# Gated power attention: gate rows by DMA into a ring, two decay tiles with the mask on POOL, and other instruction sequences on four engines

## What was changed

The running sums of the gate are transposed as float32, stored to a DRAM tensor, and read back by one DMA for each head that spreads a row of 512 values over 128 partitions, into a ring of four tiles. The two bf16 matmuls of each head and the splitting of log_G in three parts go. ACT makes the decay with four exponentials (of 512, 384, 256 and 128 columns) instead of seven, into one of two decay tiles, and POOL zeroes the blocks above the diagonal with two `affine_select` on each head. The sequences of PE, DVE, ACT and POOL are written anew, with two heads in one pass of the loop: an even head's projection stands between two of the values' matmuls, and DVE's sum of squares between two maxima. `rope`, `turn_qk`, `keep_qk` and `norm_factor` are split in two steps each and `largest` in three, with the same instructions in them. The old loops stand in the listing above and are left out here.

```diff
+                for b in range(B):
+                    sp.wait_ge(row_kept, b + 1)
+                    sp.dma_start(gate_rows[:, b * S:(b + 1) * S], gate_t[:, b * S:(b + 1) * S]).then_inc(gate_stored, 16)
...
+                    act.activation(gate_t[:, b * S:(b + 1) * S], row_ps[b % 2][:, :], ACT.Copy).then_inc(row_kept, 1)
...
-                link(dve.tensor_copy(rest[:, :, :], sums[:, :, :]))
-                for z in range(GATE_PARTS):
-                    part = parts[:, :, z * GATE_PART:z * GATE_PART + KV]
-                    link(dve.tensor_copy(part_b[:, :, :], rest[:, :, :]))
-                    link(dve.tensor_copy(part, part_b[:, :, :]))
-                    link(dve.tensor_tensor(rest[:, :, :], rest[:, :, :], part, ALU.subtract))
...
-                        last = pe.transpose(row_ps[b % 2][:, t * P:(t + 1) * P], parts[:, b * TB + t, :], net.ident[:, :])
+                        last = pe.transpose(row_ps[b % 2][:, t * P:(t + 1) * P], sums[:, b * TB + t, :], net.ident[:, :])
...
-        decay = sb("decay", [P, SCORE_W])
+        gate_row = [sb(f"gate_row{u}", [P, S]) for u in range(GATE_RING)]
+        decay = [sb(f"decay{u}", [P, SCORE_W]) for u in range(2)]
...
-                net.clear_retired(sp)
+                sp.wait_ge(gate_stored, 16 * B)
+                for h in range(heads):
+                    b, g = divmod(h, KV)
+                    c["decay_made"].wait(sp, h + 1 - GATE_RING)
+                    sp.dma_start(gate_row[h % GATE_RING][:, :], gate_rows[g:g + 1, b * S:(b + 1) * S].broadcast_to([P, S])
+                                 ).then_inc(gate_loaded[h % GATE_RING], 16)
+                    if h == GATE_RING - 1:
+                        net.clear_retired(sp)
...
-                        in1=decay[:, at:at + width].unsqueeze(1).broadcast_to([P, RATIO, width]),
+                        in1=decay[h % 2][:, at:at + width].unsqueeze(1).broadcast_to([P, RATIO, width]),
...
+                for h in range(-2, heads + 4, 2):
+                    if there(h - 2):
+                        largest(h - 2, 1)
+                    if there(h - 3):
+                        sum_squares(h - 3)
+                    if there(h - 2):
+                        largest(h - 2, 2)
+                        largest(h - 2, 3)
+                    if there(h):
+                        rope_cos(h)
+                        rope_sin(h)
+                    if there(h - 2):
+                        read_top(h - 2)
+                    if there(h - 1):
+                        weigh(h - 1, "x")
+                    if there(h):
+                        add_qk(h)
+                    if there(h - 2):
+                        divide(h - 2)
+                    if there(h - 1):
+                        weigh(h - 1, "y")
+                        weigh(h - 1, "z")
+                    if there(h - 4):
+                        add_group(h - 4)
+                    if there(h - 1):
+                        largest(h - 1, 1)
+                        largest(h - 1, 2)
+                    if there(h - 2):
+                        sum_squares(h - 2)
+                    if there(h - 1):
+                        largest(h - 1, 3)
                     if there(h + 1):
+                        rope_cos(h + 1)
+                        rope_sin(h + 1)
+                    if there(h - 1):
+                        read_top(h - 1)
+                    if there(h + 1):
+                        add_qk(h + 1)
+                    if there(h):
+                        weigh(h, "x")
+                        weigh(h, "y")
+                    if there(h - 1):
+                        divide(h - 1)
                     if there(h):
                         weigh(h, "z")
...
+                def mask_diagonal(h):
+                    c["decay_made"].wait(pool, h + 1)
+                    rows = decay[h % 2]
+                    for both in (rows[:, 0:2 * S].rearrange("p (z w) -> p z w", z=2)[:, :, 0:P],
+                                 rows[:, SCORE_AT[3]:SCORE_AT[3] + 2 * P].rearrange("p (z w) -> p z w", z=2)):
+                        last = pool.affine_select(out=both, in_=both, compare_op=ALU.is_ge, fill=0.0, base=0,
+                                                  pattern=[[0, 2], [1, P]], channel_multiplier=-1)
+                    c["decay_ready"].by(last)
...
+                for h in range(-2, heads + 3, 2):
+                    if there(h - 3):
+                        normalise(h - 3)
+                    if there(h):
+                        mask_diagonal(h)
+                    if there(h - 2):
+                        add_eps(h - 2)
+                        power(h - 2)
+                    if there(h + 1):
+                        mask_diagonal(h + 1)
+                    if there(h - 2):
+                        normalise(h - 2)
+                    if there(h - 1):
+                        add_eps(h - 1)
+                        power(h - 1)
...
+                def make_decay(h):
                     b, g = divmod(h, KV)
+                    act.wait_ge(gate_loaded[h % GATE_RING], 16 * (h // GATE_RING + 1))
+                    c["weighed_z"].wait(act, h - 1)
                     for i in range(TB):
                         at = block_at(i, i)
+                        last = act.activation(decay[h % 2][:, at:at + (TB - i) * P], gate_row[h % GATE_RING][:, i * P:],
                                               ACT.Exp, bias=neg_gate_all[:, b * TB + i, g:g + 1], scale=0.5)
...
+                for h in range(-6, heads + 0, 2):
+                    if there(h + 1):
+                        square_y(h + 1)
+                    if there(h + 2):
+                        square(h + 2, "z")
+                    if there(h + 4):
+                        keep_v(h + 4)
+                    if there(h + 2):
+                        keep_o(h + 2)
                     if there(h):
+                        keep_y(h)
+                    if there(h + 4):
+                        make_decay(h + 4)
+                    if there(h + 3):
+                        square(h + 3, "x")
                     if there(h + 1):
+                        keep_y(h + 1)
+                    if there(h + 4):
+                        keep_k(h + 4)
+                        keep_q(h + 4)
+                    if there(h + 3):
+                        square(h + 3, "y")
+                        square(h + 3, "z")
+                    if there(h + 2):
+                        square_y(h + 2)
+                    if there(h + 3):
+                        keep_o(h + 3)
+                    if there(h + 5):
+                        make_decay(h + 5)
+                        keep_v(h + 5)
+                    if there(h + 4):
+                        square(h + 4, "x")
+                        square(h + 4, "y")
+                    if there(h + 5):
+                        keep_q(h + 5)
+                        keep_k(h + 5)
...
-                    c["decay_ready"].wait(pe, min(h + 3, heads))
...
                     c["y_copied"].wait(pe, first + OUT_GROUP)
-                    c["y_raw"].wait(pe, min(h, heads))
...
+                for h in range(-2, heads + 4, 2):
                     if there(h):
+                        turn_q(h)
+                    if there(h - 4):
+                        output_group(h - 4)
+                    if there(h + 1):
+                        project(h + 1)
+                    if there(h - 1):
+                        value(h - 1, (0, 1, 3))
+                        turn_top(h - 1)
+                        value(h - 1, (2,))
+                    if there(h):
+                        score(h, "x")
                         score(h, "y")
+                    if there(h - 1):
+                        turn_o(h - 1)
+                    if there(h + 1):
+                        turn_q(h + 1)
+                        turn_k(h + 1)
+                    if there(h):
+                        score(h, "z")
+                    if there(h - 2):
+                        turn_y(h - 2)
+                    if there(h):
+                        value(h, (0, 3, 1))
+                    if there(h + 2):
+                        project(h + 2)
+                    if there(h):
+                        value(h, (2,))
+                        turn_top(h)
+                    if there(h + 1):
+                        score(h + 1, "x")
+                    if there(h):
+                        turn_o(h)
+                    if there(h + 1):
+                        score(h + 1, "y")
+                    if there(h - 1):
+                        turn_y(h - 1)
+                    if there(h + 1):
+                        score(h + 1, "z")
+                    if there(h + 2):
+                        turn_k(h + 2)
```

More of the change, by code:

```diff
@@ L57 @@
 DEN_EPS, HEAD_EPS = 1e-6, 1e-9
-MASKED = -1.0e30
-GATE_PARTS, GATE_PART = 3, 32
-GATE_ROWS = GATE_PARTS * GATE_PART
+GATE_RING = 4
 SCORE_AT = {0: 0, 1: S, 3: S + 3 * P, 2: 2 * S}
@@ L1235, in power_attention @@
```

(170 more changed lines are left out.)

24 lines of the change are left out of this document (3 added, 21 removed).

## What the kernel has to compute

```
s      = einsum('bthd,bshd->bhts', rope(q), rope(k)) / 8
logits = 2 * log(|s| + 1e-30) + log_G[t] - log_G[s]      # log_G: running sum of log_sigmoid(gate)
logits = where(tril, logits, -inf)
a      = exp(logits - max(logits))
y      = (a @ v) / (sum(a) + 1e-6)
y      = (y - mean(y)) / sqrt(var(y) + 1e-9) * ln_w
out    = y.reshape(B, T, 1024) @ w_proj
```

## Baseline

| | before |
|---|---|
| median of 3 runs | 1860.29 us (1856.07 to 1860.47) |
| the profiled execution | 1856.25 us, span 1854.4 us |
| PE, DVE, ACT, POOL busy over the span | 79%, 68%, 58%, 35% |
| attention, the loop over heads | about 865 to 1700 us of the span |
| granted clock of PE in 1000 to 1600 us | 1.00 |

### Profiler output for the unedited kernel

The page is one execution under the profiler, slowest core; times in us unless marked ns, Lnnn a source line. Parts: engine busy times, 40 slices in busy tenths (PEclk is TensorE's granted clock), DMA queues, the critical chain, the costliest instruction groups (busy, mean ns, idle before and its releaser), DMA issues. The chain is left out here.

```text
span 1854.4 us, 29762 instructions
## 1 busy us (share of the span) xinstructions
PE 1470.8 (79%) x9556; PEld 1070.6 (58%) x9556; DVE 1260.0 (68%) x2690; ACT 1073.6 (58%) x2666; POOL 651.0 (35%) x650
## 2 busy tenths in 40 slices
PE   3699648946994237946999999999999999985790
PEld 3599613446994227934556555555555555555790
DVE  5665368566553765553888888888888888875541
ACT  5366456563663334633676667667776667654460
POOL 0387374004863725260112222222212222220526
PEclk8699869976997557956999999999999999995895
DMA  6122421011221232210000000000000000001223
GB/s 207 36 69 75 149 53 26 1 52 35 72 74 47 74 99 59 57 47 1 1 1 1 1 1 1 1 1 1 1 1 1 1 1 1 1 1 46 57 57 91
DMA packets 74792, 69.48 MB, mean 37 GB/s; under 512 B 12192, under 2 KB 66992, under 8 KB 74384
## 3 DMA queue, kind: packets, MB, share of 16 engines
q1 hardware_dynamic: 61456, 40.55, 7.1%
q0 software_dynamic: 13184, 27.03, 6.0%
HBM read 42.63 MB, written 24.90 MB: 36 GB/s over the span
## 5 line engine op out<-in xcount | busy, mean ns | idle before, releaser
L622 POOL DMA_INDIRECT m_xg<-xn_rows,m_row_of x220 | 246.3, 1119 | 399.2 <-POOLq L457 299.4
L666 ACT ACTIVATE m_hid<-m_h_ps,m_wb 128x128 f32<-128x128 f32 x880 | 251.8, 369 | 127.7 <-PE m_h_ps L692 127.1
L640 DVE COPY m_wb<-l_experts 128x1156 f32 x220 | 178.9, 815 | 163.8 <-DVE m_ys L652 150.1
L692 PE MATMUL m_h_ps<-m_xg_t,m_wb 128*128 128x128 f32 x1760 | 239.2, 280 | 0.3
L1573 ACT ACTIVATE pa_a<-pa_a 128x1024 f32<-128x1024 f32 (+1 forms) x192 | 175.6, 915 | 102.5 <-DVE pa_a L1476 100.2
L700 PE MATMUL m_y_ps<-m_wb,m_hid 128*128 128x128 f32 x1760 | 233.7, 276 | 1.4 <-ACT m_hid L666 1.4
L1552 POOL TENSOR_TENSOR pa_y_rstd<-pa_sq_sum,pa_head_eps 128x8 f32<-128x8 f32 x64 | 12.9, 201 | 629.8 <-DVE pa_sq_sum L1516 629.8
L1476 DVE SCALAR_TENSOR_TENSOR pa_a<-pa_s_ps,pa_decay 128x1024 f32<-128x1024 f32 (+1 forms) x192 | 196.9, 1039 | 43.9 <-PE pa_o_ps L1707 25.2
L692 PEld LDWEIGHTS m_h_ps<-m_xg_t,m_wb 128*128 128x128 f32 x1760 | 220.7, 197 | 0.9 <-issue 0.9
L700 PEld LDWEIGHTS m_y_ps<-m_wb,m_hid 128*128 128x128 f32 x1760 | 215.1, 193 | 2.1 <-ACT m_hid L666 2.1
L1692 PE MATMUL pa_s_ps<-pa_q_t,pa_k_t 64*128 64x512 f32 (+3 forms) x1024 | 191.5, 472 | 0.9 <-ACT pa_k_t L1606 0.9
(11 more groups left out here) (272 smaller groups left out, 2819.4 us busy)
## 6 DMA issues: line engine op xcount, KB each, us to landing
y_slots<-m_ys SPq DMA_DIRECT2D x220, 64.0 KB, 1.5
l_experts<-in_l_experts_dram SPq DMA_DIRECT2D x2, 4624.0 KB, 15.4
xn_rows<-m_nm_xn SPq DMA_DIRECT2D x24, 256.0 KB, 2.3
m_xg<-xn_rows,m_row_of POOLq DMA_INDIRECT x220
stream<-in_x_dram SPq DMA_DIRECT2D x8, 256.0 KB, 4.5
m_yl<-y_slots,m_slot_of POOLq DMA_INDIRECT x128, 2.5
xn_rows<-m_cm_xn SPq DMA_DIRECT2D x8, 256.0 KB, 2.2
out_dram<-stream SPq DMA_DIRECT2D x8, 256.0 KB, 2.4
```

The source lines that it names most:

```text
L622: pool.indirect_dma_start(xg[j % R][:, :], None, net.xn_rows, bass.IndirectOffsetOnAxis(ap=row_of[:, j:j + 1], axis=0)).then_inc(gathered[ ...
L640: c["w_ready"].by(dve.tensor_copy(wb[j % W_RING][:, :], flat(experts.weights[:, bass.ds(e, 1), :])))
L666: last = act.activation(hid[j % 2][:, k, :], h_ps[j % 2][:, k, :], ACT.Gelu, bias=wb[j % W_RING][:, B1_AT + k:B1_AT + k + 1])
L692: last = pe.matmul(h_ps[j % 2][:, k, :], wb[j % W_RING][:, k * P:(k + 1) * P], xg_t[j % 2][:, :], start=True, stop=True, skip_group_check= ...
```

## A guess before measuring

PE was taken to bound the loop; without two matmuls a head would take 11.5 us, saving 0.7 us a head, 45 us over 64 heads: 1860 - 45 = 1815 us, range 1785 to 1842.

## Timing with the edit

The edit saved 3.1% of the run time.

| | before | after |
|---|---|---|
| median | 1858.73 us (4 runs) | 1801.57 us (1799.6 to 1804.07, 4 runs) |
| ratio | | 0.9692, 95% interval 0.968 to 0.9704 |
| the profiled execution | 1856.25 us, span 1854.4 us | 1802.33 us, span 1800.6 us |

What follows compares the result with a forecast made beforehand.

Steps and rivals of the forecast that it cites:

- what goes is on the path: Loop over heads, PE: removing two bf16 matmuls of 0.389 and 0.385 us a head saves 49.5 us over 64 heads.
- in the loop over heads PE sets the pace: Loop before the change: PE bounds it, with 12.0 of 12.2 us a head, against DVE 10.6 and ACT 8.6.
- DVE is then 92% busy, and a few waits between the two should cost a little more: Changed loop: PE needs 11.4 us a head, DVE stays at 10.6, and waits between them make it 11.5.
- POOL's masks: Loop, POOL: two added masks take at most about 1 us a head, while POOL waits 452 of 600 us.
- The row loads: Loop, DMA: loads of 256 KB a head run four heads ahead on queues that move 1 GB/s now.
- Which I take as even: Around the loop: DVE no longer splits the sums, a store and a load come in; taken as no net change.
- The strongest way to the other side: Loop: DVE waiting for the even head's projection, or PE for POOL's y, 1.2 us more a head, would give 1892 us.

## Looking back

### Why the prediction was right in its number and only in part in its cause

**The time.** 1815 us was forecast from 1860, a gain of 45 us, with a range of 1785 to 1842. Measured were 1801.6 us, a gain of 57. A pace of 11.5 us a head was forecast, and 11.47 came. That the number fits is in part luck: the gain was put down to two matmuls that go, and by themselves they bring little of it.

**The main cause.** Two things had to change together. The gate's new path takes two bf16 matmuls off PE, and the new instruction sequences let the loop follow. With the gate by DMA, the masks on POOL and two decay tiles, but the old sequences, the kernel took 1839.4 us, 17 us less than before, and PE stood idle for 0.8 us a head instead of 0.2. With the new sequences on top it takes 1801.6 us, 38 us less. (Together 55 us, counted from the 1856.7 us that the kernel before took beside these runs.) Part of these 38 us is the room on PE: with two spare bf16 matmuls in each head on PE the new sequences are worth 24 us instead of 38. Of the 17 us, 7 came with the decay in one tile and the mask beside DVE's third maximum (1849.4 us), of which 4.1 lie ahead of the loop's first result. Two tiles with the decay made earlier bring the last 10, as much as the time by which the mask had slowed that maximum.

**The step that failed: "what goes is on the path: the two bf16 matmuls cost PE 0.389 and 0.385 us a head, together 0.77, and over 64 heads 49.5 us".** The size was right as PE's own time: without them, in the old sequences, PE is busy for 561.78 of 600 us, which hold 49.8 heads; that is 11.28 us a head instead of 12.04. The place was wrong. In the old sequences a head then takes 12.05 us instead of 12.26, so only about 0.2 of the 0.77 us came back, and the rest became idle time of PE. Nor has a piece of work on PE one price. Two bf16 matmuls of the same shape, put side by side ahead of the turn of y, moved PE's next step by 0.38 us in one half of the pass and by 0.11 in the other, and cost 17 us in the new sequences and about 3 in the old. The Trainium skill says in Perfetto Trace Analysis, Identifying the Most-Contended Engine, that matmul busy time is no good measure of how near TensorE is to its limit, because the instructions are pipelined. The spare pair agrees with it: each of its rows says 0.38 us, and both together moved the next step by that much. The removed pair doesn't: its mask alone, 0.39 us by its row, had added 0.46 us (2.12 instead of 1.66) between the values' matmuls and the turn of the maxima.

**The premise "in the loop over heads PE sets the pace" was half of the truth.** The old loop had two limits at nearly one height. One is PE's work, 12.04 us a head. The other held the old sequences at 12.05 us a head even when PE's work had fallen to 11.28. By the waits of that kernel it is an exchange between DVE and PE: of 600 us DVE waits 60.9 for PE, and PE, which before had waited only 7.8 us for DVE, waits 36.9. In each head DVE takes the three maxima, PE turns them, and DVE had nothing but the sum of squares to do until it could read them. The timeline of the kernel before, DVE alone, the times in brackets being the wait just before:

```profile
1217.53 0.42 DVE L1491 TENSOR_TENSOR pa_top<-pa_top,pa_a 128x256 f32<-128x256 f32 x1
...
1217.88 0.67 DVE L1516 TENSOR_REDUCE pa_sq_sum<-pa_y_sq 128x8 f32<-128x504 f32 x1
...
1219.63 1.23 DVE L1496 TENSOR_REDUCE pa_top_row<-pa_s_ps 128x8 f32<-128x1024 f32 x1 [1.09 <-PE pa_s_ps L1719]
```

In the changed kernel the next head's rope, 1.7 us of work, fills that time, and the read starts without a wait:

```profile
1217.14 0.42 DVE L1484 TENSOR_TENSOR pa_top<-pa_top,pa_a 128x256 f32<-128x256 f32 x1
...
1217.47 0.95 DVE L1445 TENSOR_TENSOR pa_rope_a<-pa_p_ps,pa_rope_c 128x768 f32<-128x768 f32 x1
...
1218.34 0.95 DVE L1449 TENSOR_TENSOR pa_rope_b<-pa_p_ps,pa_rope_s 128x768 f32<-128x768 f32 x1
...
1219.20 1.22 DVE L1489 TENSOR_REDUCE pa_top_row<-pa_s_ps 128x8 f32<-128x1024 f32 x1
```

DVE's account fits it. Before, a head was 10.6 us of DVE's work and 1.65 of idle time (81 us over 49 heads); after, 10.5 and 1.0 (53 us over 52.3 heads). The wait for the turned maxima went (42.2 us to 1.2), and smaller waits at other places came (22.7 and 22.0 us). With rope put back behind the read, and nothing else altered, the kernel took 1957.7 us, so the new order can't do without it there. But that is four times the 38 us and brought waits that neither kernel had, among them 63.5 us of PE for a copy by ACT. How much of the 38 us comes from rope's place and how much from the other moved steps stays open.

The new sequences with the old gate matmuls were not run. By an estimate from the rows they would leave PE 11.26 + 0.77 = 12.03 us of work a head, against the 12.26 us that a head took, so the new sequences alone could bring at most some 15 us, if the matmuls cost there what they cost before.

**The step "DVE is then 92% busy, and a few waits between the two should cost a little more" held in its number, 91.1%, but DVE isn't the limit.** One more DVE addition of about 0.4 us a head left the changed kernel at 1801.8 us. PE is nearer to it: spare matmuls that moved its steps by 16 us in all cost 17.

**What held.** POOL's masks were estimated at most at 1 us a head, and took 0.8. The row loads land 3.3 us after issue, four heads ahead, and no engine waits for them in the window. **"Which I take as even" missed a little**: PE began the loop's first projection 2.8 us earlier (862.2 instead of 865.0). A likely reason, which no run tested, is that the splitting of the sums took longer than the store and the load, for which no projection waits.

**The strongest way to the other side,** new waits for the projection or for POOL's y, came only in small: PE's weight load waits 8.6 of 600 us for y, and DVE waits 22.7 us for the output matmuls.

### What to carry to other kernels

A PE that shows 98% busy can be one of two limits of nearly the same height. Taking work from it then brings little until the other limit is lifted as well: here 17 us with the old sequences, and 55 with both. Before the whole gain is given to the busiest engine, look for the wait of the second busiest that comes back in each pass, and ask what independent work could stand between the request and the answer. When a sum comes out right, test its main term by itself: take it out, or put it back, in both orders. Put it back at its own place, because the same kind of matmul cost 0.46 us at one place and 0.11 for two at another.

### What the runs showed of the hardware

POOL's `affine_select` on 128x256 and a DVE maximum with both inputs in SBUF slow each other while they run together: the maximum took 0.67 us instead of 0.42, and the two masks took 0.95 us instead of 0.77. The Trainium skill says in GPSIMD Engine Reference, Key points, that GpSimd shares its SBUF interfaces with VectorE and contends with instructions of two SBUF inputs; this trace agrees. In the kernel with one decay tile that maximum took 0.153 us more on the mean, 9.8 us over 64 heads, and that kernel is 10 us slower than the one in which they don't meet.

Two bf16 128x512 matmuls side by side, ahead of the transposes of y, took PE 0.38 us together at a granted clock of 1.00, while each row said 0.38. One bf16 128x512 matmul that stood between float32 matmuls of the values took 0.46 us of PE's time there (2.12 instead of 1.66), while its row said 0.39. Why the second costs so much more isn't shown.
